# Edge lists in 128 equal rows, and counts as the stationary operand in the last pass of a graph network

## The edit

Each edge list is loaded as 128 rows of 1562 edges, and the 64 edges left over go one each into the next column of the first 64 partitions (before: 127 rows of 1563 and a shorter last one). The first edges of the rows that the check of the order needs come under a semaphore of their own, and the records go out in three parts. The last block of the node features is loaded in two pieces. In the last pass the three pieces of the features lie side by side (192 columns) and move, and a 128 x 128 block of the counts is stationary; the sums come out with nodes in partitions, the chunks alternate between two halves of PSUM, and VectorE adds the three pieces, scaled, to what it holds. The copies out of PSUM by ScalarE and VectorE and the turning matmuls of the last pass are gone.

```diff
-RUN = -(-E // BLK)
-LAST_RUN = E - (BLK - 1) * RUN
+RUN = E // BLK
+EXTRA = E - BLK * RUN
+QUEUED = 112
+LAST_ROWS = 96
...
-                sp.dma_start(to[0:BLK - 1, 0:RUN], flat[0:(BLK - 1) * RUN].rearrange("(p e) -> p e", e=RUN)).then_inc(arrived, 16)
-                sp.dma_start(to[BLK - 1:BLK, 0:LAST_RUN], flat[(BLK - 1) * RUN:E].rearrange("(o e) -> o e", o=1)).then_inc(arrived, 16)
-                if to is dst_i:
-                    sp.dma_start(next_i[0:BLK - 2, :], flat[RUN:(BLK - 1) * RUN].rearrange("(p e) -> p e", e=RUN)[:, 0:1],
-                                 allow_slow_non_contiguous=True).then_inc(arrived, 16)
-                    sp.dma_start(next_i[BLK - 2:BLK - 1, :], flat[(BLK - 1) * RUN:(BLK - 1) * RUN + 1].rearrange("(o e) -> o e", o=1)).then_inc(arrived, 16)
+                sp.dma_start(to[:, 0:RUN], flat[0:BLK * RUN].rearrange("(p e) -> p e", e=RUN)).then_inc(arrived, 16)
+                sp.dma_start(to[0:EXTRA, RUN:RUN + 1], flat[BLK * RUN:E].rearrange("(p o) -> p o", o=1)).then_inc(arrived, 16)
+            firsts = ap['dst'][RUN:BLK * RUN].rearrange("(p e) -> p e", e=RUN)
+            sp.dma_start(next_i[0:QUEUED, :], firsts[0:QUEUED, 0:1], allow_slow_non_contiguous=True).then_inc(next_in, 16)
+            sp.dma_start(next_i[QUEUED:BLK - 1, :], firsts[QUEUED:BLK - 1, 0:1], allow_slow_non_contiguous=True).then_inc(next_in, 16)
...
-            dve.wait_ge(dst_in, 64)
+            dve.wait_ge(dst_in, 32)
...
             dve.drain().then_inc(record_ready, 1)
+            nc.vector.memset(falls_at[:, RUN:RUN + EXTRA], 0.0)
+            dve.wait_ge(next_in, 64)
...
             def classes(c):

-                dve.wait_ge(agg_turned, CHUNKS + c + 1)
-                nc.vector.tensor_tensor(chunk_of(GI, c), psum[:, 4, 0:CB * D].rearrange("p (a f) -> p a f", a=CB), chunk_of(GI, c), ALU.add).then_inc(last_kept, 1)
+                dve.wait_ge(agg_done, 2 * CHUNKS + c + 1)
+                for k in range(3):
+                    for h in range(2):
+                        b0, b1 = c * CB + 4 * h, c * CB + min(4 * h + 4, CB)
+                        at = c % 2 * 4
+                        of = psum[:, at:at + b1 - b0, (3 * h + k) * D:(3 * h + k + 1) * D]
+                        last = nc.vector.scalar_tensor_tensor(GI[:, b0:b1], of, 1.0 / UNIT, GI[:, b0:b1], ALU.mult, ALU.add)
+                    if k < 2:
+                        dve.drain()
+                last.then_inc(last_kept, 1)
...
-            def turn_back(c):
-
-                pe.wait_ge(last_kept, c + 1)
-                for b in range(CB):
-                    to = psum[:, 4, b * D:(b + 1) * D]
-                    nc.tensor.matmul(to, TA[:, b * BLK:(b + 1) * BLK], fold[:, 0:D], start=True, stop=False)
-                    last = nc.tensor.matmul(to, TB[0:D, b * BLK:(b + 1) * BLK], unscale[0:D, 0:D], start=False, stop=True)
-                last.then_inc(agg_turned, 1)
+            def last_pass(c, g):
+
+                pe.wait_ge(cnt_in[g], c * 32 + 32 * (5 * CHUNKS + 1))
+                for j in range(GRP):
+                    r = g * GRP + j
+                    for b in range(CB):
+                        at = b // 4 * 3 * D
+                        last = nc.tensor.matmul(psum[:, c % 2 * 4 + b % 4, at:at + 3 * D], counts_of(g, j)[:, b * BLK:(b + 1) * BLK], Hn[:, r, :],
+                                                start=(r == 0 and b < 4), stop=(r == NB - 1), skip_group_check=True)
...
-            pass_end(0, 5)
-            with pe.Fori(1, CHUNKS) as c:
+            for c in range(1, CHUNKS):
+                if c == 1:
+                    pe.wait_ge(second_kept, CHUNKS + 1)
+                else:
+                    pe.wait_ge(last_kept, c - 1)
                 for g in range(NGRP):
-                    pass_group(c, g, 5, H12n, H3n)
-                    if g == 0:
-                        turn_back(c - 1)
-                pass_end(c, 5)
-            turn_back(CHUNKS - 1)
+                    last_pass(c, g)
```

More of the change, by code:

```diff
@@ L186, in gnn_kernel @@
         next_i, o = view(o, [BLK, 1], i32)
+        extra_i, o = view(o, [1, EXTRA], i32)
         hist_row, o = view(o, [BLK, 2, TILES], bf16)
@@ L189, in gnn_kernel @@
         ints, _ = view(o, [BLK, 4, TILES], i32)
-        falls_at, _ = view(o, [BLK, RUN], fp32)
+        falls_at, _ = view(o, [BLK, RUN + EXTRA], fp32)
         hot_row, o = view(o, [BLK, 2 * HB // 2, 2 * (HS + SUBS)], bf16)
@@ L233, in gnn_kernel @@
         src_in = sem("src_in")
+        next_in = sem("next_in")
         ea_in = sem("ea_in")
@@ L338, in gnn_kernel @@
         assert n <= build_at + 32052
-        H12n, n = view(at - 4 * NP, [BLK, NB, 2 * D], bf16)
-        H3n, _ = view(n, [BLK, NB, D + 1], bf16)
+        Hn, _ = view(at - 4 * NP, [BLK, NB, 3 * D], bf16)
         XC, at = view(at - 4 * NP, [BLK, NB, D], fp32)
@@ L482, in _ @@
             for flat, to, arrived in ((ap['dst'], dst_i, dst_in), (ap['src'], src_i, src_in), (ap['edge_weight1'].rearrange("e o -> (e o)"), ea_raw, ea_in)):
-                sp.dma_start(to[0:BLK - 1, 0:RUN], flat[0:(BLK - 1) * RUN].rearrange("(p e) -> p e", e=RUN)).then_inc(arrived, 16)
-                sp.dma_start(to[BLK - 1:BLK, 0:LAST_RUN], flat[(BLK - 1) * RUN:E].rearrange("(o e) -> o e", o=1)).then_inc(arrived, 16)
-                if to is dst_i:
-                    sp.dma_start(next_i[0:BLK - 2, :], flat[RUN:(BLK - 1) * RUN].rearrange("(p e) -> p e", e=RUN)[:, 0:1],
-                                 allow_slow_non_contiguous=True).then_inc(arrived, 16)
-                    sp.dma_start(next_i[BLK - 2:BLK - 1, :], flat[(BLK - 1) * RUN:(BLK - 1) * RUN + 1].rearrange("(o e) -> o e", o=1)).then_inc(arrived, 16)
+                sp.dma_start(to[:, 0:RUN], flat[0:BLK * RUN].rearrange("(p e) -> p e", e=RUN)).then_inc(arrived, 16)
[3 more added lines that the diff above has]
+            sp.dma_start(next_i[QUEUED:BLK - 1, :], firsts[QUEUED:BLK - 1, 0:1], allow_slow_non_contiguous=True).then_inc(next_in, 16)
+            sp.dma_start(next_i[BLK - 1:BLK, :], ap['dst'][BLK * RUN:BLK * RUN + 1].rearrange("(o e) -> o e", o=1)).then_inc(next_in, 16)
+            sp.dma_start(extra_i[:], ap['dst'][BLK * RUN:E].rearrange("(o e) -> o e", o=1)).then_inc(next_in, 16)
             sp.wait_ge(pads_set, 8)
@@ L508, in _ @@
             sp.dma_start(records[0:BLK * RUN, :].rearrange("(p e) c -> p (e c)", p=BLK), record[:, 0:RUN, :].rearrange("p e c -> p (e c)")).then_inc(record_out, 16)
-            sp.dma_start(records[BLK * RUN:TILES * BLK, :].rearrange("(p e) c -> p (e c)", p=BLK), record[:, RUN:TILES, :].rearrange("p e c -> p (e c)")).then_inc(record_out, 16)
-            sp.wait_ge(record_out, 48)
+            sp.dma_start(records[BLK * RUN:BLK * (RUN + 1), :], record[:, RUN, :]).then_inc(record_out, 16)
+            sp.dma_start(records[BLK * (RUN + 1):TILES * BLK, :].rearrange("(p e) c -> p (e c)", p=BLK), record[:, RUN + 1:TILES, :].rearrange("p e c -> p (e c)")).then_inc(record_out, 16)
+            sp.wait_ge(record_out, 64)
             sp.wait_ge(starts_ready, 1)
@@ L630, in _ @@
             for to, pad in ((dst_i, NP - 1), (src_i, NP - 1), (ea_raw, 0.0)):
-                nc.gpsimd.memset(to[:, LAST_RUN:TILES], pad).then_inc(pads_set, 1)
+                nc.gpsimd.memset(to[:, RUN:TILES], pad).then_inc(pads_set, 1)
             nc.gpsimd.memset(next_i[:], NP - 1).then_inc(pads_set, 1)
@@ L832, in _ @@
             dve.drain()
+            nc.vector.tensor_tensor(falls_at[0:1, RUN:RUN + EXTRA - 1], extra_i[:, 0:EXTRA - 1], extra_i[:, 1:EXTRA], ALU.is_gt)
+            dve.drain()
             nc.vector.tensor_reduce(misfit[:, 0:1], falls_at[:], AX.X, ALU.max)
-            dve.wait_ge(x_in, 32)
+            dve.wait_ge(x_in, 48)
             nc.vector.tensor_reduce(stat[0][:], X[:], AX.X, ALU.add)
@@ L1530, in second_out @@
                 both = banks(6, 2)[:, 0:CW].rearrange("p (a f) -> p a f", a=CB)
-                nc.vector.memset(chunk_of(H3n, c)[:, :, D:D + 1], 0.0)
-                nc.vector.tensor_copy(chunk_of(H12n, c)[:, :, 0:D], both[:, :, D:2 * D])
+                nc.vector.tensor_copy(chunk_of(Hn, c)[:, :, 0:D], both[:, :, D:2 * D])
                 nc.vector.tensor_tensor(chunk_of(GI, c), both[:, :, 0:D], feature('L3_gnn_b2'), ALU.add)
                 dve.drain()
-                nc.vector.tensor_tensor(EX, both[:, :, D:2 * D], chunk_of(H12n, c)[:, :, 0:D], ALU.subtract).then_inc(second_kept, 1)
+                nc.vector.tensor_tensor(EX, both[:, :, D:2 * D], chunk_of(Hn, c)[:, :, 0:D], ALU.subtract).then_inc(second_kept, 1)
                 dve.drain()
-                nc.vector.tensor_copy(chunk_of(H12n, c)[:, :, D:2 * D], EX)
+                nc.vector.tensor_copy(chunk_of(Hn, c)[:, :, D:2 * D], EX)
                 dve.drain()
-                nc.vector.tensor_tensor(chunk_of(H3n, c)[:, :, 0:D], EX, chunk_of(H12n, c)[:, :, D:2 * D], ALU.subtract)
```

(39 more changed lines are left out.)

## The program it belongs to

```python
def _mp_layer(x, src, dst, edge_attr, W, b):     # self loops are added to src, dst, edge_attr
    ...
    msg = jnp.concatenate([x[dst2], x[src2], ea2], axis=1) @ W + b
    agg = jax.ops.segment_sum(msg, dst2, num_segments=n)
    return jax.nn.relu(agg)

def _L3_gnn_ref(x, edge_index, edge_attr, W1, b1, W2, b2):
    src, dst = (edge_index[0], edge_index[1])
    h = _mp_layer(x, src, dst, edge_attr, W1, b1)
    h = jax.nn.relu(h)
    out = _mp_layer(h, src, dst, edge_attr, W2, b2)
    return jax.nn.log_softmax(out, axis=1)

h = jnp.maximum(_layernorm(x, axis=-1), 0.0)
x = x + _L0_gnn_ref(h, src, dst)                 # degrees from src and dst, then a sum over edges
...
h = jnp.maximum(_layernorm(x, axis=-1), 0.0)
x = x + _L3_gnn_ref(h, edge_index, edge_weight1, ...)
return x
```

## Baseline

| what | us |
|---|---|
| median of 3 runs | 4518.12 (4517.07 to 4518.27) |
| the profiled execution | 4518.98 |
| its span | 4516.9 |
| TensorE busy on matmuls | 3870.6 |
| VectorE busy | 3402.5 |
| ScalarE busy | 2879.3 |

### Its profile

The page is one execution under the profiler, slowest core; times in us unless marked ns, Lnnn a source line. Parts: engine busy times, 40 slices in busy tenths (PEclk is TensorE's granted clock), DMA queues, the critical chain, the costliest instruction groups (busy, mean ns, idle before and its releaser), DMA issues.

```text
span 4516.9 us, 64954 instructions
## 1 busy us (share of the span) xinstructions
PE 3870.6 (86%) x19132; PEld 2004.2 (44%) x19133; DVE 3402.5 (75%) x5028; ACT 2879.3 (64%) x3229; POOL 516.7 (11%) x1356
## 2 busy tenths in 40 slices
PE   0549999999983998999699999987999998999998
PEld 0546666667651333333333333332333332555555
DVE  4999889889866999996699999879998987211101
ACT  1117677677753999999499999967999997000001
POOL 0005555555510000000000000000000000000000
PEclk9989999999986999999899999998999999999998
DMA  1004344334447454543255444324454541977776
GB/s 45 23 1 149 126 136 156 134 122 155 141 173 93 154 167 151 163 157 114 83 186 165 159 149 160 119 79 157 150 171 151 173 139 54 279 218 239 240 234 188
DMA packets 624622, 660.79 MB, mean 146 GB/s; under 512 B 147489, under 2 KB 590115, under 8 KB 616996
## 3 DMA queue, kind: packets, MB, share of 16 engines
q1 hardware_dynamic: 603898, 524.06, 38.9%
q10 hardware_dynamic: 20524, 134.07, 7.3%
HBM read 520.69 MB, written 137.34 MB: 146 GB/s over the span
## 4 chain that ended last, share of the span: by engine, by line
PE 17%; issue 14%; DVE 8%; DVEq 8%; ACT 5%; DMA 0%; ACTq 0%; SPq 0%
PE psum L1945 12%; DVE sb_arena L1432 5%; ACT sb_arena L2310 4%; DVEq L1435 4%; DVEq L1395 3%; PE psum L1900 2%; DVE sb_arena L1397 2%; ACT psum L2302 1%; PE psum L1991 0%; PE psum L1911 0%; PE psum L1990 0%; DVE sb_arena L1525 0%; PE psum L1974 0%; PE psum L1972 0%; PE psum L1962 0%
## 5 line engine op out<-in xcount | busy, mean ns | idle before, releaser
L1900 PE MATMUL psum<-sb_arena 128*65 128x448 f32 x4116 | 1729.4, 542 | 190.0 <-DVE sb_arena L1432 177.6
L1432 DVE SCALAR_TENSOR_TENSOR sb_arena<-sb_arena 128x896 f32<-128x896 f32 x1029 | 1071.4, 1088 | 206.7 <-ACT sb_arena L2310 189.7
L2302 ACT ACTIVATE psum<-sb_arena,sb_sj 128x896 f32 (+1 forms) x1029 | 1041.0, 1012 | 219.3 <-PE psum L1878 95.9
L2310 ACT ACTIVATE sb_arena<-psum,sb_sj 128x896 f32<-128x896 f32 x1029 | 1019.7, 991 | 96.9 <-PE psum L1911 96.5
L1397 DVE CUSTOM_DVE_ANT_0 sb_arena<-sb_arena 128x6272 uint8<-128x6272 uint8 (+2 forms) x189 | 990.5, 5240 | 74.0 <-DMA sb_arena<-linked 32.7
L1900 PEld LDWEIGHTS psum<-sb_arena 128*65 128x65 f32 x4116 | 557.0, 138 | 881.9 <-issue 501.4
L950 DVE TENSOR_SCALAR sb_arena<-sb_arena 128x392 f16<-128x392 f16 x2352 | 651.1, 344 | 0.0
L1911 PE MATMUL psum<-sb_arena,sb_ones 128*128 128x448 bf16 x2058 | 567.0, 358 | 45.8 <-ACT sb_arena L2279 25.0
L1945 PE MATMUL psum<-sb_arena 128*128 128x448 f16 (+1 forms) x2744 | 544.7, 359 | 33.3 <-DVE sb_arena L1525 22.5
L1687 PE MATMUL psum<-sb_arena 128*128 128x392 f16 x2352 | 476.6, 339 | 38.7 <-DVE sb_arena L950 28.8
L2127 ACT ACTIVATE sb_arena<-psum 128x784 f16<-128x784 f32 x392 | 322.8, 823 | 281.8 <-PE psum L1687 278.7
(11 more groups left out here) (295 smaller groups left out, 2217.3 us busy)
## 6 DMA issues: line engine op xcount, KB each, us to landing
sb_arena<-counts SPq DMA_DIRECT2D x490, 784.0 KB, 6.4
sb_arena<-linked SPq DMA_DIRECT2D x147, 784.0 KB, 7.6
counts<-sb_arena ACTq DMA_DIRECT2D x56, 1344.0 KB, 4.8
linked<-sb_arena ACTq DMA_DIRECT2D x60, 784.0 KB, 3.4
sb_arena<-records SPq DMA_DIRECT2D x784, 6.0 KB, 1.7
counts<-sb_arena ACTq DMA_DIRECT2D x1, 5488.0 KB, 16.5
records<-sb_arena SPq DMA_DIRECT2D x1, 3126.0 KB, 8.9
counts<-sb_arena ACTq DMA_DIRECT2D x14, 112.0 KB, 1.7
```

What stands on the lines that cost most here:

```text
L1432: nc.vector.scalar_tensor_tensor(YE[:, r % RING, :], YE[:, r % RING, :], 1.0, counts_of(g, j), ALU.min, ALU.mult).then_inc(p_ready, 1)
L1900: last = nc.tensor.matmul(psum[0:D + 1, t, 0:HALF], HF[:, r * (D + 1):(r + 1) * (D + 1)], YE[:, r % RING, t * HALF:(t + 1) * HALF], start= ...
L2302: nc.scalar.activation(stage_of(odd, r), of.rearrange("p (t d) -> p t d", t=2), ACT.Relu, bias=sj8[:, r:r + 1], scale=1.0 - SLOPE).then_in ...
L2310: nc.scalar.activation(YE[:, r % RING, :].rearrange("p (t d) -> p t d", t=2), stage_of(odd, r), ACT.Exp, bias=sj2[:, r:r + 1]).then_inc(e_ ...
```

## On the chip

Faster: a run takes 3.4% less time than it did.

The changed kernel takes 4360.84 us (median of 4 runs, 4360.20 to 4368.34) against 4518.19 us for the one before (4517.07 to 4519.90): a ratio of 0.9655, 95% interval 0.9638 to 0.9672, or 157 us less. The time forecast was 4380 us with a range of 4358 to 4425; the measured one lies in it, near the lower end.

| stretch | before, us | after, us | gained, us |
|---|---|---|---|
| start to the first matmul of the last pass | 4170.03 | 4111.39 | 58.6 |
| first chunk of the last pass (with the dense steps of the layer before) | 47.62 | 37.18 | 10.4 |
| the other six chunks, to the last matmul | 281.73 | 198.90 | 82.8 |
| last matmul to the end | 17.52 | 11.23 | 6.3 |

What follows compares the result with a forecast made beforehand. The prediction took VectorE's wait for the edge lists to bound the start and TensorE the last pass; 4518 - 50 - 88 = 4380 us, between 4358 and 4425.

Steps and rivals of the forecast that it cites:

- 47.1 us a chunk: Last pass before the change: 196 matmuls in 33.54 + 5.52 us, 1.8 us of PSUM copies, 6.25 us of turning back.
- The start: Edge-list loads: VectorE waits 59.6 us; spreading 128 equal rows over sixteen engines should gain 50 us.
- the 10 us of waiting that the prediction left over: At the start, of the 59.6 us wait, kept for the start of transfers and the node features sharing them.
- TensorE's new pace: Last pass: 343 matmuls of 192 columns a chunk, at 85 ns (29 us) or 106 ns (36 us).
- The feared way to a slower kernel: Last pass: weight loads of 132 ns not hidden, 74 us a chunk, 188 us lost, 4656 us; slower had chance 0.03.
- The chunk: Last pass: 34 us a chunk instead of 47.1, so 13.1 x 7 = 92 us gained.
- The floor of 32.6 us: Last pass: time for a chunk's 11.24 MB of counts to come in at about 345 GB/s.
- the 6.25 us that the prediction read off the chain: Last pass: turning back in each chunk of the old kernel, expected to go entirely.
- The end: Last pass: some 4 us lost to the longer last addition and starting, cutting its 92 us gain to 88 us.
- the forecast gain of 138 us: Whole kernel: 50 us from the start and 88 us from the last pass, taken off 4518 us.

## Afterwards

### Why the prediction was right, and which terms it mis-sized

**The main cause.** The kernel became 157 us faster for two separate reasons. At the start, each edge list had been carried by a single DMA engine: 59.6 us of VectorE's waiting became 0.6 us, and everything after began 58.6 us earlier. In the last pass, TensorE had set the time at 47.2 us a chunk; with the counts stationary there is less work for it and nothing to turn back, and a chunk takes 33.15 us, which is the time that its counts need to come in. That pass and the end of the kernel took 99.6 us less. With the new last pass alone the kernel took 4417.3 us, with the old rows merely split into loads of 112 and 15 rows 4457.7 us, against 4516.5 us before on the same chip. In the traces the split lists bring the last pass forward by 54.1 us, and the new last pass with the end takes 247.0 us with the old loads and 247.3 us with the new: the two gains don't depend on each other.

**A part of the gain that the prediction had not seen.** In the profiled execution of the kernel before, the granted clock in six chunks of the last pass was 0.93 on average. In the profiled execution with the split lists, whose last pass is the same code, it was 1.00; a chunk took 44.4 us instead of 47.2, and the stretch from the first matmul of that pass to the end 331.0 us instead of 346.9. So some 16 of the 99.6 us are what the fallen clock cost the kernel before, in an execution in which it fell; at a clock of 1.00 the new last pass gains about 84 us (331.0 to 247.3). The prediction took its 47.1 us a chunk from an execution with the fallen clock and didn't notice that.

**The start: right in its mechanism, 8.6 us too small.** The prediction said that a load of 127 rows goes through one engine, that 128 rows spread over sixteen, and that the wait saved shifts all that follows. Before, the transfers ran at 27 GB/s with a busy share of 0.07 of sixteen engines; after, at 290 GB/s with all of them busy. That it is the number of rows in one load, and not their length, was shown by the split of the old rows: 59.6 us of waiting became 4.3. The Trainium skill, "DMA: Bandwidth & Descriptors", section "Why a DMA increments its semaphore by 16 and not by 1", says that a load is split over the largest number of engines up to 16 that divides the slowest dimension of both its sides, so 127 partitions get one; these rates agree. The mis-sized term is the 10 us of waiting that the prediction left over: VectorE prepares constants of its own until 9.9 us, the destinations were there by then, and only 0.6 us of waiting for the sources remained. The wait had been counted from the start of the transfer, when it begins only where the waiting engine runs out of other work.

**TensorE's new pace: right by one of two estimates.** From the 448-column matmuls the prediction scaled 85 ns for 192 columns, from short matmuls of 147 columns 106 ns (in proportion to the columns their 87 ns would have given 113). With the bytes out of the way TensorE ran 343 of them in 28.59 us, 83.4 ns each. The short matmuls were a bad measure: they came in bursts that waited for VectorE, and in the last 5 us of the stretch that was read the granted clock was 0.50. The feared way to a slower kernel, that each weight load would be paid in full, did not come true: a load lasts 97 ns in the trace and the matmuls follow every 83 ns, so the loads overlap with the matmuls before them. The Trainium skill, "TensorE: Matmul & The Clock Gate", section "Back-to-back issue gap", gives columns / 2.4 + 2.5 ns, 82.5 ns here, but for an isolated matmul, and says that this counts too little where each short matmul follows a weight load. Here it fits such a stream within 1 ns, and the measurement decides.

**The chunk: forecast 34 us, measured 33.15 us.** The floor of 32.6 us that the prediction took from 345 GB/s was nearly the answer: the counts came in at 339 GB/s throughout. That they, and not TensorE, set the time is shown by loading 11 of 14 parts of the bytes with as many loads: 28.9 us a chunk and 4336.5 us in all. The forecast lay close partly by luck: its 34 us was set between TensorE's 29 and 36 us and not worked out as the larger of TensorE's time and the transfers'. So of TensorE's shortening by 18.3 us a chunk (47.2 to 28.9), 4.2 us went into waiting for counts and are not in the measured gain.

**What the last pass's gain consists of.** From 47.2 us, 2.8 us are the clock (44.4 us with the old last pass at 1.00). With the turning cut to one block of seven a chunk took 40.0 us, 4.4 us less again, so all seven blocks cost 4.9 us at that clock; the 6.25 us that the prediction read off the chain held some of the clock's fall. From 40.0 us, the last block (0.5 us), the narrower matmuls (37.7 us for 196 become 28.6 us for 343) and the copies no longer waited for (1.8 us) leave 28.6 us; 28.9 us were measured with fewer bytes, and the transfers hold the chunk at 33.15.

**The end: wrong in sign.** The prediction took off 4 us for a longer last addition and for starting. From the last matmul to the end it was 17.5 us and is 11.2: the copy and the turning of the last chunk went as well, and the six additions take 2.3 us. That is 10.3 of the 20 us by which the forecast gain of 138 us fell short; the start is 8.6, the chunks are the rest.

### What to carry to other kernels

Look for long stretches in which the busy share of the DMA engines sits near one sixteenth: there look at a load's row count. Here cutting 127 rows into a multiple of sixteen and a rest repaired it without touching the layout. Price the wait saved from the moment the waiting engine has nothing else to do. When an engine's work in a streamed stage is shortened, divide the bytes of a step by the rate of an unbroken stretch of transfers before the gain is added up: past that floor a faster engine buys nothing. The chain may then show load issues in place of bytes; a run with fewer bytes and as many issues tells bytes from a fixed price of issuing. And before a difference of medians is put down to an edit, compare the granted clock in the stretches that the edit doesn't touch: here it was worth 16 us.

### What the runs showed of the hardware that had not been expected

In one execution, short fp32 matmuls of 64 columns between long 16-bit ones (fourteen pairs in the records of a chunk) went with a fall of the granted clock from 1.00 to 0.50, that is from 2.4 to 1.2 GHz: it was 0.50 from 4272 to 4278 us, with the turning running from 4269.16 to 4275.41. Over chunks two to seven of the last pass the mean was 0.93, and 168 of the long matmuls took 33.54 to 34.86 us. In another execution the same fourteen pairs ran at 1.00 in each of these chunks, and the 168 matmuls took 32.2 us, as they did with two pairs. So the same code in the same place can be granted either clock; what decided it is open.

The 128 x 128 weight load shows 97 ns in the trace and yet one was finished every 83 ns, so the length of a load in the records is not its price. The counts streamed in at 339 GB/s, within 320 to 344 in every slice of 195 us but the last; no run here went past that rate for this load over a whole chunk, though single slices of 1.25 us reached 381 in the kernel before.
